# Sort loops written out, part one-hots kept from counting to placing, and separate tables for two layer results

## The edit

The two sort passes call every block in Python, so that no loop is left on VectorE, TensorE and, in placing, on any engine; addresses become constants. The part one-hots of all tiles are stored in counting and read again in placing. The reciprocal root of the norm beside the sort moves from GpSimd to a ScalarE root and a VectorE reciprocal, and the order of VectorE's work inside a block is changed. The edge payload is sent without a copy. conv2 and sage2, whose results no gather reads, write their products and sums to two tables of their own instead of two halves of a row. The mean layers' division by the degree moves from VectorE, with a line broadcast by DMA, to the scale of ScalarE's copy of the product.

```diff
+def all_blocks(blocks, body, unroll):
+
+
+    for b in range(blocks):
         body(b, b % unroll, b // unroll)
...
-        oh_part, oh_col = pair("oh_part", [P, 2, TB, P], F16), pair("oh_col", [P, 2, TB, NCOL], F16)
+        oh_part, oh_col = pair("oh_part", [P, TILES, P], F16), pair("oh_col", [P, 2, TB, NCOL], F16)
...
-        junk, junk2 = sb("junk", [P, 2, TB, NCOL]), sb("junk2", [P, 2, TB, P])
+        key_i, bits = [t[:, 0, 0:TILES] for t in key_row], [t[:, 1, 0:2 * TILES].rearrange("p (i t) -> p i t", i=2) for t in key_row]
+        junk, junk2 = sb("junk", [P, 2, TB, NCOL], F16), sb("junk2", [P, 2, TB, P], F16)
...
-                beside(store_x, 2, False)(b, s, turn)
+                beside(store_x, 3, False)(b, s, turn)
...
-        def make_onehots(dve, w, b, s, done):
+        def column_onehots(dve, w, b, s, done):
             for j in range(TB):
-                at = bass.ds(b * TB + j, 1)
-                dve.tensor_scalar(oh_part[w][:, s, j, :], k.row_iota[:, :], kpart[w][:, at], None, ALU.is_equal).then_inc(done, 1)
-                dve.tensor_scalar(oh_col[w][:, s, j, :], k.col_iota[:, :], kcol[w][:, at], None, ALU.is_equal).then_inc(done, 1)
+                t = b * TB + j
+                dve.tensor_scalar(oh_col[w][:, s, j, :], k.col_iota[:, :], kcol[w][:, t:t + 1], None, ALU.is_equal).then_inc(done, 1)
...
             def find_offset(m, q, t):
-                dve.wait_ge(rstd_done, m + 1)
+                dve.wait_ge(root_done, m + 1)
                 if later(m, 4):
                     dve.wait_ge(xn_done, m - 3)
+                dve.reciprocal(rstd[:, q, :], root[:, q, :]).then_inc(rstd_done, 1)
+                dve.wait_ge(rstd_done, m + 1)
                 dve.scalar_tensor_tensor(offset[:, q, :], mv[:, q, :, 0], -1.0, rstd[:, q, :], ALU.mult, ALU.mult).then_inc(offset_done, 1)
...
-                    make_onehots(dve, w, b, s, onehots[w])
+                    for t in range(b * TB, b * TB + TB):
+                        dve.tensor_scalar(oh_part[w][:, t, :], k.row_iota[:, :], kpart[w][:, t:t + 1], None, ALU.is_equal).then_inc(parts[w], 1)
+                    column_onehots(dve, w, b, s, onehots[w])
 
             def counting(b, s, turn):
+                two_slots(count)(b, s, turn)
                 beside(find_offset, 1, False)(b, s, turn)
-                two_slots(count)(b, s, turn)
                 beside(statistics, 0, False)(b, s, turn)
 
-            run_blocks(dve, EDGE_BLOCKS, counting, 4)
+            all_blocks(EDGE_BLOCKS, counting, 4)
...
-                make_onehots(dve, w, b, s, onehots2[w])
-
-                dve.tensor_copy(key_now[w][:, s, :], k.payload[w][:, bass.ds(b * TB, TB), 0]).then_inc(keys_staged[w], 1)
-
-            def rank_block(w, b, s, turn):
-                dve.wait_ge(keys_staged[w], b + 1)
-                dve.wait_ge(rows_in[w][s], turn * 16 + 16)
-                if later(b, 1):
-                    dve.wait_ge(ranked[w], b * TB)
-                for j in range(TB):
-
-                    dve.scalar_tensor_tensor(junk2[:, w, j, :], key_row[w][:, s, j * P:(j + 1) * P], key_now[w][:, s, j:j + 1], k.before[:, :],
-                                             ALU.is_equal, ALU.mult, accum_out=rank[w][:, s, j:j + 1]).then_inc(ranked[w], 1)
+                column_onehots(dve, w, b, s, onehots2[w])
 
             def place_block(b, s4, turn4):
                 s, turn = s4 % 2, turn4 * 2 + s4 // 2
-                beside(find_offset, 1, True)(b, s4, turn4)
                 for w in BOTH:
                     prepare(w, b, s, turn)
+                beside(find_offset, 1, True)(b, s4, turn4)
+                beside(statistics, 0, True)(b, s4, turn4)
                 for w in BOTH:
-                    rank_block(w, b, s, turn)
-                    if later(b, 1):
-                        dve.wait_ge(found_ok[w], b * TB)
-                beside(statistics, 0, True)(b, s4, turn4)
+                    dve.wait_ge(rows_in[w][s], turn * 16 + 16)
+                    if later(b):
+                        dve.wait_ge(place_ready[w], b - 1)
                 for j in range(TB):
                     for w in BOTH:
+                        if later(b, 1):
+                            dve.wait_ge(ranked[w], b * TB + j - 3)
+                        dve.scalar_tensor_tensor(junk2[:, w, j, :], key_row[w][:, s, j * P:(j + 1) * P], k.payload[w][:, b * TB + j, 0:1], k.before[:, :],
+                                                 ALU.is_equal, ALU.mult, accum_out=rank[w][:, s, j:j + 1]).then_inc(ranked[w], 1)
+                    for w in BOTH:
 
                         dve.wait_ge(looked[w], b * TB + (j + 1))
+                        if later(b, 1):
+                            dve.wait_ge(found_ok[w], b * TB + j - 3)
                         dve.scalar_tensor_tensor(junk[:, w, j, :], look[w][:, j % 2, 0:NCOL], 1.0, oh_col[w][:, s, j, :],
                                                  ALU.mult, ALU.mult, accum_out=found[w][:, s, j:j + 1]).then_inc(found_ok[w], 1)
                 for w in BOTH:
@@ -488,10 +495,9 @@
                     dve.wait_ge(found_ok[w], b * TB + TB)
                     dve.wait_ge(ranked[w], b * TB + TB)
 
-                    dve.scalar_tensor_tensor(place[w][:, s, :], found[w][:, s, :], 1.0, rank[w][:, s, :], ALU.add, ALU.add).then_inc(cargo_ready[w], 1)
-                    dve.tensor_copy(cargo[w][:, s, :, :], k.payload[w][:, bass.ds(b * TB, TB), :]).then_inc(cargo_ready[w], 1)
-
-            run_blocks(dve, EDGE_BLOCKS, place_block, 4)
+                    dve.scalar_tensor_tensor(place[w][:, s, :], found[w][:, s, :], 1.0, rank[w][:, s, :], ALU.add, ALU.add).then_inc(place_ready[w], 1)
+
+            all_blocks(EDGE_BLOCKS, place_block, 4)
...
-                        pe.wait_ge(onehots2[w], b * (2 * TB) + 2 * (j + 1))
                         if j >= 1 or later(b, 1):
                             pe.wait_ge(turned_kept[w], b * TB + j)
-                        pe.transpose(turned[w][:, 0:P], oh_part[w][:, s, j, :], k.ident16[:, :]).then_inc(turned_ok[w], 1)
+                        pe.transpose(turned[w][:, 0:P], oh_part[w][:, b * TB + j, :], k.ident16[:, :]).then_inc(turned_ok[w], 1)
                     for w in BOTH:
+                        pe.wait_ge(onehots2[w], b * TB + j + 1)
                         pe.wait_ge(base_ready[w], b * TB + (j + 1))
-                        pe.matmul(total[w][:, 0:NCOL], oh_part[w][:, s, j, :], oh_col[w][:, s, j, :], start=False, stop=False,
+                        pe.matmul(total[w][:, 0:NCOL], oh_part[w][:, b * TB + j, :], oh_col[w][:, s, j, :], start=False, stop=False,
...
+            def find_root(m, q, t):
+                act.wait_ge(aggr_done, m * TB + TB)
+                if later(m, 4):
+                    act.wait_ge(rstd_done, m - 3)
+                act.activation(root[:, q, :], mv[:, q, :, 1], ACT.Sqrt, bias=k.eps[:, 0:1]).then_inc(root_done, 1)
...
-            def rstd_of(m, q, t):
-                pool.wait_ge(aggr_done, m * TB + TB)
-                if later(m, 4):
-                    pool.wait_ge(xn_done, m - 3)
-                pool.tensor_tensor(shifted[:, q, :], mv[:, q, :, 1], k.eps[:, :], ALU.add).then_inc(shift_done, 1)
-                pool.wait_ge(shift_done, m + 1)
-                pool.tensor_tensor(rstd[:, q, :], shifted[:, q, :], k.neg_half[:, :], ALU.pow).then_inc(rstd_done, 1)
-
-            run_blocks(pool, EDGE_BLOCKS, beside(rstd_of, 0, False), 4)
-
             def send(b, s, turn):
                 for w in BOTH:
-                    pool.wait_ge(cargo_ready[w], b * 2 + 2)
+                    pool.wait_ge(place_ready[w], b + 1)
                     pool.nop(nofuse=True)
                     for j in range(TB):
                         pool.indirect_dma_start(out=k.sorted_dram[w][:, :], out_offset=bass.IndirectOffsetOnAxis(ap=place[w][:, s, j:j + 1], axis=0),
-                                                in_=cargo[w][:, s, j, :], in_offset=None).then_inc(sent[w][s], 16)
-
-            def placing(b, s, turn):
-                beside(rstd_of, 0, True)(b, s, turn)
-                two_slots(send)(b, s, turn)
-
-            run_blocks(pool, EDGE_BLOCKS, placing, 4)
+                                                in_=k.payload[w][:, b * TB + j, :], in_offset=None).then_inc(sent[w][s], 16)
+
+            all_blocks(EDGE_BLOCKS, send, 2)
...
-                for pair in k.pair:
-                    sp.dma_start(pair[bass.ds(b * PART, PART), D:2 * D].rearrange("(p r) c -> p r c", p=P),
+                for rows in (k.pair[0][:, D:2 * D], k.pair[1][:, D:2 * D], k.apart[1]):
...
-        halves = pair.rearrange("r (h c) -> (r h) c", h=2)
+        ends, at_ends = (pair[1], k.at_end[1]) if apart else (pair.rearrange("r (h c) -> (r h) c", h=2), k.at_pair)
...
-                sp.dma_start(scale[:, s, :], as_row(line[cols]).to_broadcast([P, BLK])).then_inc(lines_in[s], 16)
+                if not mean:
```

(107 more changed lines are left out.)

55 lines of the change are left out of this document (27 added, 28 removed).

## What the kernel has to compute

```python
x = _layernorm(x + _L0_gnn_ref(x, edge_index, node_vec, ...))           # edge attention, 8 heads
x = _layernorm(x + _L1_gnn_ref(x, edge_index, edge_weight1, ...))       # two gated convolutions (conv1, conv2)
x = _layernorm(x + _L2_gnn_ref(x, edge_index, ...))                     # attention with self loops, feed-forward
x = _layernorm(x + _L3_gnn_ref(x, ..., src, dst))                       # three mean layers (sage0, sage1, sage2)
# one mean layer of the last block:
msg    = h[src]
summed = jax.ops.segment_sum(msg, dst, num_segments=n)
deg    = jax.ops.segment_sum(jnp.ones(src.shape, h.dtype), dst, num_segments=n)
neigh  = summed / jnp.maximum(deg, 1.0)[:, None]
return h @ Ws.T + neigh @ Wn.T + b
```

## The kernel as it stood

| | |
|---|---|
| time, median of 3 runs | 6651.19 us (6647.87 to 6654.49) |
| profiled execution: its own time, its span | 6654.49 us, 6652.7 us |
| busy: TensorE (PE), VectorE (DVE), ScalarE (ACT), GpSimd (POOL) | 66%, 67%, 43%, 65% |
| mean granted clock of TensorE over the profile | 0.851 |
| moved by DMA | 1217.69 MB, mean 183 GB/s |

### Profiler output for the unedited kernel

The page is one execution under the profiler, slowest core; times in us unless marked ns, Lnnn a source line. Parts: engine busy times, 40 slices in busy tenths (PEclk is TensorE's granted clock), DMA queues, the critical chain, the costliest instruction groups (busy, mean ns, idle before and its releaser), DMA issues. The chain is left out here.

```text
span 6652.7 us, 93973 instructions
## 1 busy us (share of the span) xinstructions
PE 4373.8 (66%) x17989; PEld 2627.6 (39%) x17989; DVE 4452.9 (67%) x13586; ACT 2854.5 (43%) x5929; POOL 4350.1 (65%) x4820
## 2 busy tenths in 40 slices
PE   4566663444468878865588887999956656655530
PEld 1133332333345545533355554444434444433320
DVE  6788885777744456679788886888833345555668
ACT  2244442444434434457533334888822223322237
POOL 1166665777767777743477774666667777777766
PEclk6588886777789999999999998999977778889975
DMA  3333334444467779889633331323257678889989
GB/s 115 129 105 93 93 97 120 140 139 139 115 176 208 203 246 279 276 289 373 237 85 84 86 82 64 104 99 104 93 182 209 203 252 277 276 274 321 327 289 339
DMA packets 900528, 1217.69 MB, mean 183 GB/s; under 512 B 125383, under 2 KB 532122, under 8 KB 900294
## 3 DMA queue, kind: packets, MB, share of 16 engines
q1 hardware_dynamic: 774130, 968.42, 46.2%
q0 software_dynamic: 122304, 245.49, 12.3%
q10 hardware_dynamic: 3910, 1.98, 0.1%
HBM read 789.45 MB, written 426.51 MB: 183 GB/s over the span
## 5 line engine op out<-in xcount | busy, mean ns | idle before, releaser
L1040 POOL DMA_INDIRECT pair<-sage_y,at_pair x588 | 587.9, 1000 | 203.7 <-issue 168.8
L597 POOL DMA_INDIRECT sorted<-sort_cargo,sort_place x392 | 389.2, 993 | 217.1 <-issue 114.1
L1032 POOL DMA_INDIRECT sage_rows<-pair,at_other x392 | 392.4, 1001 | 131.7 <-issue 117.4
L1040 POOL DMA_INDIRECT pair<-conv_y,at_pair x392 | 385.2, 983 | 135.2 <-issue 113.3
L1132 PE MATMUL sage_p_m<-sage_ut,all_w 128*128 128x512 f32 x588 | 372.1, 719 | 152.0 <-DVE sage_ot L1243 148.3
L1161 ACT ACTIVATE sage_ut<-sage_p_t 128x512 f32<-128x512 f32 x294 | 175.9, 598 | 599.2 <-PE sage_p_t L1118 571.3
L1920 PE MATMUL ffn_p_h<-ffn_xt,Wf 128*128 128x512 f32 x784 | 402.6, 596 | 3.0 <-ACT ffn_xt L1950 3.0
L1928 PE MATMUL ffn_p_f<-ffn_hidden,Wf 128*128 128x512 f32 x784 | 399.8, 592 | 0.0
L530 PE MATMUL sort_look<-sort_base,sort_oh_turned 128*128 128x391 f32 x784 | 357.1, 584 | 10.6 <-DVE sort_junk L483 10.6
L1243 DVE TENSOR_SCALAR sage_ot<-sage_p_m,vec 128x512 f32<-128x512 f32 x196 | 146.0, 745 | 318.3 <-PE sage_p_m L1132 317.7
L1957 ACT ACTIVATE ffn_hidden<-ffn_p_h,vec 128x512 f32<-128x512 f32 x392 | 268.8, 686 | 143.2 <-PE ffn_p_h L1920 143.2
(11 more groups left out here) (317 smaller groups left out, 14452.3 us busy)
## 6 DMA issues: line engine op xcount, KB each, us to landing
sage_a<-pair SPq DMA_DIRECT2D x196, 512.0 KB, 7.0
pair<-sage_yo SPq DMA_DIRECT2D x294, 256.0 KB
pair<-layer_zeros SPq DMA_DIRECT2D x98, 512.0 KB
pair<-conv_yo SPq DMA_DIRECT2D x196, 256.0 KB
conv_a<-pair SPq DMA_DIRECT2D x98, 512.0 KB, 5.4
value_a<-pair SPq DMA_DIRECT2D x98, 512.0 KB
last_a<-pair SPq DMA_DIRECT2D x98, 512.0 KB
sage_same<-same SPq DMA_DIRECT2D x147, 256.0 KB
```

The lines of the kernel that those rows point to most:

```text
L597: pool.indirect_dma_start(out=k.sorted_dram[w][:, :], out_offset=bass.IndirectOffsetOnAxis(ap=place[w][:, s, j:j + 1], axis=0), in_=cargo[ ...
L1032: pool.indirect_dma_start(out=rows[:, b % 4, j * W:(j + 1) * W], out_offset=None, in_=source[0:NPAD, :], in_offset=bass.IndirectOffsetOnAx ...
L1040: pool.indirect_dma_start(out=halves, out_offset=bass.IndirectOffsetOnAxis(ap=k.at_pair[:, t:t + 1], axis=0), in_=y[:, b % 4, j * D:(j + 1 ...
```

## Forecast, written ahead of the run

The prediction took VectorE to pace the sort, with GpSimd the floor in placing at 10.0 us a block; 218 us off VectorE, mostly let through, and perhaps 15 us from the layers gave 6,415 us, range 6,345 to 6,490.

## Timing with the edit

The kernel now needs 3.7% less time.

The kernel after the change takes 6,404.95 us (median of 4 runs, 6,402.54 to 6,408.14); the kernel before, on the same chip, 6,649.53 us (4 runs). The ratio is 0.9633, with a 95% interval of 0.9617 to 0.965. The profiled span fell from 6,652.7 to 6,405.6 us.

A forecast was written before the change was run, and what follows sets the result against it.

The forecast's parts named there:

- Waits for GpSimd's reciprocal root: In the sort, VectorE's 70.3 us of waiting for GpSimd's root would go, since the root moves to ScalarE.
- Stalls at loop turns: In the sort, VectorE's 42.7 us idle before the offset, read as 22 turns of 1.9 us, would go.
- Part one-hots kept: In the sort, half of 784 part one-hots go from VectorE: 100 us of busy time, 65 counted because neighbours overlap.
- The wait for look-ups: In the sort, about 35 of VectorE's 46.4 us waiting for the look-up matmul would go behind the interleaved ranks.
- GpSimd as the floor of placing: In placing, eight indirect transfers of 1.25 us need 10.0 us a block against 13.0; 10.5 us expected.
- TensorE's chain: In placing, TensorE's chain was estimated to need nearly the same time per block as GpSimd's 10.0 us.
- The layers: Behind the sort, larger stores and the missing scale line may bring 15 us; GpSimd issue still paces the two-table layers.
- The way to slower: In the sort, written-out code stalls on fetch twice per block, 372 us, giving about 6,800 us; slower had chance 0.03.

The follow-up runs named there:

- run 32: Not a label: the words "Inside that run" meet a count of 32 blocks; the run is the kernel before with only its sort loops written out, 6,583.56 us.

## Looking back

### Why the prediction was right

The forecast was 6,415 us, in a range of 6,345 to 6,490, from some 218 us less in the sort and 15 us less in the layers behind it. Measured: 6,404.95 us. The main cause is what the forecast named: VectorE set the pace of the sort, and the change took instructions and waits out of its stream, until GpSimd's transfers set the pace of placing, the second pass. A block of placing took 14.0 us on average before (the forecast's 13.0 us is one without a loop turn) and 10.25 us after. The sort's two passes, counting and placing, fell by 64.1 and 178.9 us, 243 us of the 247 us by which the profiled span fell. With the tables and the degree scale alone the kernel took 6,648.57 us against 6,647.06: nothing. That the forecast came within 10 us is in part luck: the sort gave 25 us more than its 218, and the 15 us expected of the layers did not come.

Step by step:

- Waits for GpSimd's reciprocal root, 70 us. Right, and all in counting, where the trace of before shows 48 such waits of up to 1.5 us. Counting fell by 64.1 us, near to 69.9 us of waits less the added reciprocals (8 us busy in counting). With the root back on GpSimd and the offset first in VectorE's block, counting grew by 54 us. The same run showed a second effect that the forecast had left out: the root's 1.5 us per block stands between GpSimd's transfers, so placing grew by 78 us as well, and the kernel took 6,541.87 us. Before the change it did not show, because VectorE's block, 12.9 us without a loop turn, was longer than eight transfers and the root, some 11.8 us.
- Stalls at loop turns, 42.7 us. The sum of the waits was right, the reading was not: the forecast had 22 turns of 1.9 us in both passes, and the trace has 10 of about 4.3 us in placing and none in counting. Blocks with a turn were also 5.3 us longer than the others, 53 us in all. With only the loops written out the kernel took 6,583.56 us against 6,651.03, 67 us less; in its trace, that of the slowest of its four runs, the stall is gone and the sort is 42 us shorter, at a granted clock of 0.80 in placing against 0.85.
- Part one-hots kept, priced at 65 us. Made again in placing, they cost 79.5 us (6,484.43 us). The price by starts is some 54 us, 0.14 us for each of 392, against 99 us of busy time: the 0.25 us apiece overlap the neighbours. The Trainium skill, "VectorE: DVE Perf Modes", section "The DRAIN you can't avoid", has the next Vector instruction start once the pipe is empty, and adds that one that is not held starts earlier; the trace agrees with the addition, with starts 0.17 us apart behind instructions of 0.25 us. The rest came with later look-ups: 29 of 48 blocks were a further 1 us longer, against seven in the kernel after. TensorE waited for these one-hots again, and its granted clock was 0.91 instead of 0.98; how much is due to each is not shown.
- The wait for look-ups, 46.4 us, of which 35 us were to go. It fell to 3.8 us. The forecast gave this to the order of VectorE's work, in which the ranks of edges inside a tile now stand between the look-up products. The granted clock of TensorE in placing also rose, from 0.85 to 0.98, and the mean look-up matmul fell from 584 to 520 ns; the shortest and the longest are the same in both, some 490 and 860 ns, so the mean fell with the clock. The clock bears on it: in the run with only the loops written out, which has the old order, VectorE waited 51.6 us in 437 us of placing at a clock of 0.75 and 10.6 us in 173 us at 0.91. How much is left to the new order was not measured by itself.
- GpSimd as the floor of placing, 10.0 us a block, and 10.5 us expected. The trace has 10.25 us on average (492.1 us for 48 steps of place). That the floor is GpSimd's was tested by leaving out three of VectorE's four statistics instructions a block, 32 us in all: the kernel took 6,397.03 us, 8 us less, with GpSimd's transfers back to back and the sort's last one 1.2 us earlier. The forecast also named TensorE's chain as nearly as long. That holds: VectorE's places gained only 6.4 us of the 32, and its waits for the look-up rose to 14.3 us.
- The layers, 15 us. This is the term that was mis-sized: with the layers' part alone the ratio was 1.0003, between 0.06% gained and 0.13% lost, so at most 4 us gained. The DMA share of sage2 fell from 0.97 to 0.86, but GpSimd's transfers there come at the same pace, 344 in 460 us against 345. The forecast had said that GpSimd paces these layers, and then allowed a gain all the same.

The three undone parts cost 79.5, 136.9 and (done alone) 67 us, 283 us together, more than the gain of 245 us. They are not independent: what VectorE saves in one is in part given back as a wait for TensorE or GpSimd in another. The new order of the ranks, the dropped copies and the 16-bit scratch output were not tried by themselves.

The way to slower that the forecast named, written-out code that stalls as at a loop turn, twice a block, for a time of about 6,800 us, did not come: VectorE's waits without a releaser in placing are 0.3 us or less each after the change.

### What to carry to other kernels

Take the distance of starts in the timeline as the own price of an instruction, and look for what it delays besides: the part one-hots were 54 us by starts, 99 us by busy time and 79.5 us when measured. Look up in which stretch a summed wait lies before dividing it by a count. After a cut on the pacing engine, name the next floor at once: here the eight indirect transfers a block, which made the move of a 1.5 us root off GpSimd worth more than the wait that it removed. And when a row says what paces a stage (344 transfers in 460 us), expect little from less traffic or fewer vector instructions there: here they were worth nothing, even at a DMA share of 0.97.

### What the hardware showed that was not expected

- A loop turn stalls VectorE in the long loop and not in the short one. Placing before the change had 3,069 VectorE instructions in its window of about 49 blocks, some 250 a turn of four, and stalled 10 times by about 4.3 us, once at each turn back of its 11 rounds; counting had some 25 a block, 100 a turn, and did not show a stall. The Trainium skill, "Runtime: NRT & Kernel Launch", section "Instruction fetch mechanics", says that instructions are fetched ahead in sequence and that a taken branch to a target outside the current window has to wait for a fetch. The trace agrees in that the written-out placing, with far more code, shows no such stall; the fetch itself is in no row of these runs.
- An indirect transfer takes GpSimd 0.96 us and 0.3 us to the next, 1.26 us, for rows of 16 bytes in the sort; in layer 0, with rows of 512 and 528 bytes, it is 1.25 us. Between these sizes the row's size does not show.
- The granted clock of TensorE in placing did not follow its busy share. With the loops alone written out it was 0.80, lower than with the loops (0.85), although TensorE was busy for 484.82 of 635 us against 463.32 of 680; the busy time itself grows when the clock falls, since a look-up matmul takes some 860 ns at the lower level and 490 at the full one. Inside that run 32 blocks of 13.6 to 13.9 us at a clock of about 0.75 were followed by 14 of 12.5 us at 0.90, on the same work. In the kernel after it was 0.98 at 405.77 of 500 us, and each of the seven short falls of the clock came with one block some 1.4 us longer. Why the clock fell for so long in the one run stays open.
